# More staging slots, paired V stores, padded weight rows and a spread of casts and loads in the first stages of an attention and FFN kernel

### Which function is being tuned?

```python
# layernorm has no weights; eps 1e-5
a = layernorm(x)
q, k, v = a @ Wq + bq, a @ Wk + bk, a @ Wv + bv        # split in 16 heads of 64
attn = softmax(q @ k.T / sqrt(64)) @ v                  # within a sequence
x = x + layernorm(attn @ Wo + bo)
b = layernorm(x)
h = silu(b @ wg.T) * (b @ wu.T)                         # wg, wu, wd: int32 / 127
x = x + layernorm(h @ wd.T)
```

### What was edited?

- x tiles of blocks 0 to 4 use four slots (the two of xin, and the two of xr, which is not yet in use); all four are loaded first, ahead of the biases, and the first block's normalization is put in another order.
- K and Q tiles of blocks 0 to 4 are staged in eight slots that lie in ln3_t, and V tiles in three slots that lie in xf; both tiles are not yet in use by their owners, which wait for those stores.
- A V slot holds two neighbouring key tiles, in all blocks, and one store writes both: runs of 528 bytes in place of 264. Later V tiles have one such double slot in place of two single ones.
- Rows of the cast weights in DRAM are 2112 elements apart, 2048 of them used.
- In the prologue block 0 does all K before V, Q of block 0 comes last, and the loads of the Q weights wait for chunks 17 to 23. In block 0 Q of blocks 2 and 3 come first, then block 4.
- Four casts and four copies of weights go into the prologue; the rest of the casts come every 6.8 gaps (before: four at once, then every 6), the copies every 12 gaps (before: 8). The five first ring loads are at gaps 91 to 115 and the two xr loads at 106 and 112 (before: all at 104).

```diff
+NEK = 8
+NEV = 3
+NX4 = 20
+ROW = 2048 + 64
...
+    def take_kst(self, item):
+
+        early = resident(item[0], item[1])
+        k = 2 + self.nk[1] % NEK if early else self.nk[0] % 2
+        self.nk[early] += 1
+        self.kuses[k] += 1
+        self.kslot[item] = (k, self.kuses[k])
+
+    def take_vst(self, item):
+        early = resident(item[0], item[1])
+        k = 1 + self.nv[1] // 2 % NEV if early else 0
+        if item[3] % 2 == 0:
+            self.vuses[k] += 1
+        self.nv[early] += 1
+        self.vslot[item] = (k, self.vuses[k])
...
+def xin_slot(n):
+
+    if n < NX4:
+        return n % 4, n // 4 + 1, n - 4 if n >= 4 else None
+    use = NX4 // 4 + (n - NX4) // 2 + 1
+    return n % 2, use, n - 2 if n >= NX4 + 2 else n - 4
...
+    def ln1a_early(blk, t4):
+        def go():
+            p.take_st(p.add("ln1a", 4 * blk + t4))
+        return go, ()
+
+    def ln1b_early(blk, t4):
+        def go():
+            n = 4 * blk + t4
+            lnb_take(("ln1b", n), lnb_free(1))
+            p.add("ln1b", n)
+            xin_load(xin_next(n))
             ln1_tasks[blk][t4] = {"done": True}
         return go, ()
...
-    pro = t1_list(0) + kv_list(0)
+    pro = t1_list(0) + k_list(0) + v_list(0)
     for blk in range(1, 4):
         pro = spread(pro, t1_list(blk), len(pro) - 8, len(pro))
-        if blk == 1:
-            pro += q_list(0)
         pro += kv_list(blk)
+    pro += q_list(0)
     pro_end = q_list(1)
...
-            lay(t1_list(4), 2, 10)
-            lay(k_list(4) + q_list(4) + v_list(4), 10, 80)
-            lay(q_list(2) + q_list(3), 80, NGAP - 4)
+            t1 = t1_list(4)
+            lay(q_list(2) + q_list(3), 3, 45)
+            for t in range(4):
+                place.setdefault(19 + 6 * t, []).append(ln1a_early(4, t))
+                place.setdefault(21 + 6 * t, []).append(ln1b_early(4, t))
+                place.setdefault(24 + 6 * t, []).append(t1[t])
+            lay(k_list(4) + q_list(4) + v_list(4), 46, 112)
...
+    for n in range(4):
+        xin_load(n)
+    first = [(ln1a_early(0, t), ln1b_early(0, t)) for t in range(4)]
+    first[0][0][0]()
+    first[1][0][0]()
+    p.add("res", "k", 0)
...
     for n, c in enumerate(pro):
-        if n in (2, 30, 50):
-            ln1_start(1 + (2, 30, 50).index(n))
+        if n in (3, 24, 44):
+            ln1_start(1 + (3, 24, 44).index(n))
         c[0]()
         pump(1)
+        if c[1]:
+            chunk += 1
+            if chunk in (17, 19, 21, 23):
+                p.res_at[("res", "q", (chunk - 17) // 2)] = last_res[0]
+                p.add("res", "q", (chunk - 17) // 2)
+            if chunk >= 36 and chunk % 12 == 0:
+                item = late_casts.pop(0)
+                p.cast_after[item] = last_res[0]
+                p.add(*item)
+            if 24 < chunk <= 72 and chunk % 12 == 6:
+                p.add(*parks.pop(0))
...
-                if b == 0 and gap == 104:
+                if b == 0 and gap in (91, 97, 103, 109, 115):
+                    ring["free"].append(((gap - 91) // 6, None))
                     load_units()
-                    xr_load(0)
-                    xr_load(1)
-                if late_casts and (gap % 6 == 0 if b else gap < 4 or gap % 6 == 0):
+                if b == 0 and gap in (106, 112):
+                    xr_load((gap - 106) // 6)
+                if late_casts and 128 * b + gap >= 34 * (36 - len(late_casts)) // 5:
...
-                if parks and gap % 8 == 6:
+                if parks and gap % 12 == 5 and gap < 100:
                     p.add(*parks.pop(0))
...
-    WBF = {k: dram("w" + k + "_bf", [4, 128, 2048], BF16) for k in "kqvo"}
-    WBF["g"] = dram("wgu_bf", [NHC, 128, 2048], BF16)
+    WBF = {k: dram("w" + k + "_bf", [4, 128, ROW], BF16)[:, :, 0:2048] for k in "kqvo"}
+    WBF["g"] = dram("wgu_bf", [NHC, 128, ROW], BF16)[:, :, 0:2048]
...
+    def kst_ap(sl):
+        if sl < 2:
+            return kst[:, sl * 512:(sl + 1) * 512]
+        return ln3_t[:, (sl - 2) * 512:(sl - 1) * 512]
+
+    def vst_ap(sl):
+        return vst if sl == 0 else xf_bf[:, (sl - 1) * 8 * VW:sl * 8 * VW]
...
-                sl = plan.vno[item] % 2
-                kt = 4 * (blk % 4) + t4
+                if t4 % 2 == 0:
+                    continue
+                sl = plan.vslot[item][0]
+                kt = 4 * (blk % 4) + t4 - 1
                 p0 = (blk // 4) * NPAIR + 4 * n
-                dst = VD[p0:p0 + 4, :, kt * VW:(kt + 1) * VW].rearrange("j p c -> p j c")
+                dst = VD[p0:p0 + 4, :, kt * VW:(kt + 2) * VW].rearrange("j p c -> p j c")
```

More of the change, by code:

```diff
@@ L54, in __init__ @@
         self.cast_step = {}
[L55 to L58, removed]
+        self.cast_after = {}
+        self.kslot = {}
+        self.vslot = {}
+        self.kuses = [0] * (2 + NEK)
+        self.vuses = [0] * (1 + NEV)
+        self.nk = [0, 0]
+        self.nv = [0, 0]
     def add(self, *item):
@@ L77, in resident, with xin_next @@
     return kind in "kvq" and blk <= 4
+def xin_slot(n):
[3 more added lines that the diff above has]
+    return n % 2, use, n - 2 if n >= NX4 + 2 else n - 4
+def xin_next(n):
+    if n < NX4 - 4:
+        return n + 4
+    if n < NX4 - 2:
+        return n + 4
+    return n + 2 if n >= NX4 else None
 def make_plan(nseq):
@@ L122, in make_plan @@
     units_left = {}
-    ring = {"loaded": 0, "free": [(sl, None) for sl in range(RING)], "uses": [0] * RING}
+    ring = {"loaded": 0, "free": [], "uses": [0] * RING}
     def load_units():
@@ L162, in xin_load @@
     def xin_load(n):
-        if n < 4 * nblk:
+        if n is not None and n < 4 * nblk:
             p.add("xin", n)
@@ L189, in go @@
             p.add("ln1b", n)
-            xin_load(n + 2)
+            xin_load(xin_next(n))
+            ln1_tasks[blk][t4] = {"done": True}
+        return go, ()
+    def ln1a_early(blk, t4):
+        def go():
+            p.take_st(p.add("ln1a", 4 * blk + t4))
+        return go, ()
+    def ln1b_early(blk, t4):
[3 more added lines that the diff above has]
+            p.add("ln1b", n)
+            xin_load(xin_next(n))
             ln1_tasks[blk][t4] = {"done": True}
@@ L213, in go @@
             unit_done(key, item)
-            p.kno[item] = p.nk
-            p.nk += 1
+            p.take_kst(item)
             p.add(*item)
@@ L226, in go @@
                 unit_done(key, item)
-            p.vno[item] = p.nv
-            p.nv += 1
+            p.take_vst(item)
             p.add(*item)
@@ L427, in make_plan @@
             t1 = t1_list(b + 5)
+            t1_at = (104, 110, 116, 122) if b else (114, 118, 122, 126)
             for g, c in ((92, ln1a_now(b + 5, 0)), (93, ln1a_now(b + 5, 1)),
                          (94, ln1b_now(b + 5, 0)), (99, ln1a_now(b + 5, 2)),
-                         (104, t1[0]), (105, ln1b_now(b + 5, 1)),
-                         (110, t1[1]), (111, ln1b_now(b + 5, 2)), (112, ln1a_now(b + 5, 3)),
-                         (116, t1[2]), (117, ln1b_now(b + 5, 3)), (122, t1[3])):
+                         (t1_at[0], t1[0]), (t1_at[0] + 1, ln1b_now(b + 5, 1)),
+                         (t1_at[1], t1[1]), (t1_at[1] + 1, ln1b_now(b + 5, 2)),
+                         (112 if b else 121, ln1a_now(b + 5, 3)),
+                         (t1_at[2], t1[2]), (t1_at[2] + 1, ln1b_now(b + 5, 3)),
+                         (t1_at[3], t1[3])):
                 place.setdefault(g, []).append(c)
@@ L453, in make_plan @@
                 units_left[key] += 1
[L455 to L461, removed]
+    parks = [("park", k, u) for k in "kvq" for u in range(4)]
+    late_casts = ([("cast", "o", u) for u in range(4)] + [("cast", "g", u) for u in range(NHC)]
+                  + [("castd", u) for u in range(12)])
+    for n in range(4):
[4 more added lines that the diff above has]
+    p.add("res", "k", 0)
+    first[0][1][0]()
+    first[2][0][0]()
+    p.add("res", "k", 1)
+    first[1][1][0]()
+    first[3][0][0]()
+    p.add("res", "k", 2)
+    p.add("res", "k", 3)
+    first[2][1][0]()
     p.add("vobias")
@@ L464, in make_plan @@
         p.add("res", "v", u)
[L465 to L469, removed]
+    pro.pop(0)[0]()
+    first[3][1][0]()
+    chunk = 0
     for n, c in enumerate(pro):
-        if n in (2, 30, 50):
-            ln1_start(1 + (2, 30, 50).index(n))
+        if n in (3, 24, 44):
+            ln1_start(1 + (3, 24, 44).index(n))
         c[0]()
         pump(1)
+        if c[1]:
[9 more added lines that the diff above has]
+                p.add(*parks.pop(0))
     kv_load(0)
@@ L644, in build_program @@
     s_ring = [sem("ring_loaded%d" % i) for i in range(RING)]
-    s_xin = [sem("x_loaded%d" % i) for i in range(2)]
+    s_xin = [sem("x_loaded%d" % i) for i in range(4)]
     s_xr = [sem("xr_loaded%d" % i) for i in range(2)]
     s_xf = [sem("xf_loaded%d" % i) for i in range(2)]
-    s_kst = [sem("kq_stored%d" % i) for i in range(2)]
-    s_vst = [sem("v_stored%d" % i) for i in range(2)]
```

(69 more changed lines are left out.)

17 lines of the change are left out of this document (5 added, 12 removed).

### What does the profiler show before the change?

The page is one execution under the profiler, slowest core; times in us unless marked ns, Lnnn a source line. Parts: engine busy times, 40 slices in busy tenths (PEclk is TensorE's granted clock), DMA queues, the critical chain, the costliest instruction groups (busy, mean ns, idle before and its releaser), DMA issues.

```text
span 4429.6 us, 93853 instructions; the slowest of 8 cores (4414.3 to 4429.6 us)
## 1 busy us (share of the span) xinstructions
PE 4138.4 (93%) x34703; PEld 1994.1 (45%) x35328; DVE 1581.4 (36%) x2563; ACT 2496.1 (56%) x2881; POOL 328.9 (7%) x828
## 2 busy tenths in 40 slices
PE   6866899999999999999999999999999999999998
PEld 2333444444444444444444444444444444444444
DVE  2201333334333333433333333333434343434353
ACT  2365666565555656555565655656555666666621
POOL 1000100001010000100001010000101010101010
PEclk9988999999999999999999999999999999999999
DMA  7567874545555455554555555455554444444442
GB/s 154 125 159 171 204 202 161 176 156 191 166 166 173 151 177 170 167 172 162 166 168 180 165 178 162 151 184 154 172 164 150 150 147 150 147 150 147 140 138 100
DMA packets 296445, 716.06 MB, mean 162 GB/s; under 512 B 93568, under 2 KB 142720, under 8 KB 295552
## 3 DMA queue, kind: packets, MB, share of 16 engines
q1 hardware_dynamic: 291360, 682.21, 48.6%
q0 software_dynamic: 4640, 27.79, 4.4%
HBM read 613.43 MB, written 138.94 MB: 170 GB/s over the span
## 4 chain that ended last, share of the span: by engine, by line
PE 79%; DMA 5%; ACT 5%; issue 5%; DVE 4%; SPq 1%; POOL 1%; ACTq 0%; DVEq 0%; POOLq 0%
PE ps L899 28%; PE ps L913 12%; PE ps L936 10%; PE ps L961 10%; PE ps L861 8%; PE ps L874 4%; PE ps L888 4%; ACT e_t L1027 3%; DMA q_d<-kst 2%; DMA xin<-x 2%; ACT of_t L1018 1%; PE ps L837 1%; DMA v_d<-vst 1%; DVE bst L1037 1%; PE ps L972 1%
## 5 line engine op out<-in xcount | busy, mean ns | idle before, releaser
L1027 ACT ACTIVATE e_t<-ps 128x1024 bf16<-128x1024 f32 x2048 | 1982.7, 1022 | 1030.3 <-PE ps L936 1024.0
L899 PE MATMUL ps<-ln_t,ring 128*128 128x512 bf16 x5839 | 1395.3, 380 | 53.6 <-DVE th_t L1123 11.9
L899 PEld LDWEIGHTS ps<-ln_t,ring 128*128 128x128 bf16 x6144 | 548.1, 98 | 722.0 <-issue 167.3
L961 PEld LDWEIGHTS ps<-kv_t,e_t 128*128 128x128 bf16 x16384 | 625.3, 98 | 262.9 <-issue 87.6
L913 PE MATMUL ps<-wd_t,h_t 128*128 128x512 bf16 x2920 | 691.9, 379 | 16.6 <-issue 6.1
L961 PE MATMUL ps<-kv_t,e_t 128*128 128x65 bf16 x16384 | 672.5, 194 | 18.4 <-DVE at_t L1150 18.4
L936 PE MATMUL ps<-kv_t 64*128 64x512 bf16 x4096 | 630.3, 384 | 51.1 <-ACT e_t L1027 41.8
L1123 DVE SCALAR_TENSOR_TENSOR th_t<-th_t,ps 128x512 f32<-128x512 f32 x384 | 264.0, 687 | 845.7 <-ACT th_t L1012 845.6
L1012 ACT ACTIVATE th_t<-ps 128x512 f32<-128x512 f32 x384 | 229.4, 598 | 417.6 <-PE ps L899 400.7
L913 PEld LDWEIGHTS ps<-wd_t,h_t 128*128 128x128 bf16 x3072 | 275.5, 98 | 350.1 <-issue 66.9
L1135 DVE SCALAR_TENSOR_TENSOR h_t<-th_t,ps 128x512 bf16<-128x512 f32 x384 | 263.9, 687 | 434.4 <-PE ps L899 434.1
(11 more groups left out here) (55 smaller groups left out, 1989.6 us busy)
## 6 DMA issues: line engine op xcount, KB each, us to landing
ring<-wgu_bf SPq DMA_DIRECT2D x384, 512.0 KB, 4.4
kv_t<-v_d SPq DMA_DIRECT2D x128, 528.0 KB, 5.9
kv_t<-k_d SPq DMA_DIRECT2D x128, 512.0 KB, 4.1
xin<-x SPq DMA_DIRECT2D x64, 512.0 KB, 4.8
ring<-wo_bf SPq DMA_DIRECT2D x64, 512.0 KB, 3.8
xr<-x SPq DMA_DIRECT2D x64, 512.0 KB, 5.0
x_d<-xr SPq DMA_DIRECT2D x64, 512.0 KB, 3.3
xf<-x_d SPq DMA_DIRECT2D x64, 512.0 KB, 5.8
```

What stands on the lines that cost most here:

```text
L899: t = e.matmul(bank(plan.bank[item]), u[:, c0 + di * 128:c0 + di * 128 + 128], ln3_t[:, di * 512:(di + 1) * 512], start=(di == 0), stop=(d ...
L961: t = e.matmul(ps[:, o0:o0 + 65], e_t[:, e0:e0 + 128], kv_t[:, va:va + 65], start=(kt == 0 and qt == 0), stop=(kt == 15), skip_group_check ...
L1027: e.activation(e_t[:, sl * 1024:(sl + 1) * 1024], ps[:, 1024 * j:1024 * (j + 1)], AF.Exp, scale=0.125).then_inc(s_exp, 1)
```

### How long did it take before?

| | |
|---|---|
| time, median of 3 | 4430.34 us (4429.7 to 4433.92) |
| profiled execution, its own time | 4431.1 us |
| its span, slowest core | 4429.6 us (cores 4414.3 to 4429.6) |
| PE busy | 4138.4 us, 93% |
| ACT busy | 2496.1 us, 56% |
| DVE busy | 1581.4 us, 36% |
| PE over 40 slices, tenths | 6866899999999999999999999999999999999998 |
| PEclk over 40 slices, tenths | 9988999999999999999999999999999999999999 |
| DMA over 40 slices, tenths | 7567874545555455554555555455554444444442 |

### What did the forecast say?

With store waits gone, ScalarE was to bound block 0. Gains of 60 us in block 0, 10 in the prologue and some 10 in block 1 gave 4430 - 80 = 4350 us, range 4322 to 4390.

### What happened to the run time?

The kernel now needs 1.7% less time.

The changed kernel is faster: the ratio to the kernel before is 0.9829, with a 95% interval of 0.9803 to 0.9855, and two executions took 4356.96 and 4360.94 us, against 4429.7 to 4433.92 before.

What follows compares the result with a forecast made beforehand.

Steps and rivals of the forecast that it cites:

- TensorE is not the limit and stores end last: Prologue and attention of block 0: TensorE busy 166 of 250 us in block 0; stores hold 153 of first 680 us.
- 157 us of work on ScalarE: Block 0 without store waits: 128 exponentials of 1022 ns, 32 evictions of 687 ns, four copies of 1 us; 185 us expected.
- The reason given for block 0: Block 0: evictions wait for the store two before, with two staging slots each; without these waits 60 us off.
- the small term of the prologue: Prologue: loses 10 us of its x waits; the first load, its statistics and the weights stay.
- its term: Start of block 1: loses some 10 us of its waits for ring loads, which were 2.4% of 680 us.
- From block 2 on nothing: Block 2 and later: PE is over 96% busy, so nothing changes.
- The rival, the same bytes in less time and so longer transfers: Early stages: longer transfers, store waits return as x, kv and ring load waits; about 4440 us; slower given 0.03.

### Why was the prediction right, and where its reasons were not?

**The main cause.** The kernel became 1.7% faster because the early staging slots (eight for K and Q, three double ones for V) let evictions go on while stores land (for V this counts the pairing too, which halves the stores). With both put back to what they were and all else of the change kept, the kernel took 0.9986 (0.997 to 1.0002) of the time before; the median span of its cores in the traced execution was 4422.3 us, against 4426.0 before and 4349.4 with the whole change, and over all nine executions it was 4414 to 4423, with 4427 to 4435 for the kernel before on the same chip. So some 65 to 73 of the 77 us go when the staging goes. With casts, copies and ring loads put back to the old gaps and the rows of the weights unpadded, but all slots kept, it was 4368.4: 19 us are what spread and padding add, once the slots are there. What the whole new staging brings to the kernel before, with nothing else of the change, was not run (eight K and Q slots alone brought 20 us), nor was the pairing of V stores separated from their slots, nor the new order of the prologue undone.

**TensorE is not the limit and stores end last: right.** In the kernel before, stores of K, Q and V were 22.5% of the chain of the first 680 us. The evictions of its prologue waited for them like this (slowest core; us, times, longest):

```profile
ACT kst L1003 <- DMA k_d<-kst: 55.3, 12, 16.2
...
DVE vst L1074 <- DMA v_d<-vst: 30.6, 12, 5.4
...
ACT kst L1003 <- DMA q_d<-kst: 20.1, 8, 8.8
```

With the staging of before and the rest of the change, the evictions of K and Q in the prologue of the slowest core waited 92.9 us for K stores and 22.8 us for Q stores, those of V 80.1 us for V stores; in the changed kernel they wait for TensorE.

**The total and the stage: right in number, in part by luck.** The forecast was 4350 us, 0.982 of the time before; the measured ratio is 0.9829, and two executions took 4357 and 4361. Of the 80 us the prologue was to give 10, block 0 60 and block 1 10; they gave 19, 57 and -2, so the total fits because the errors of the prologue and of block 1 cancel. Block 0 was to go from 245 to 185 us; its median went from 242.8 to 186.0, which is in part luck too. The prediction had 157 us of work on ScalarE as what bounds block 0, and no term for the 28 us from there to 185. Of the 185.8 us on the slowest core ScalarE was busy 148.1 and TensorE 153.3, and ScalarE alone did not bound the stage: its chain runs over lines of TensorE to 62%, over the exponentials to 13%.

```profile
by line: PE ps L962 30.7%; PE ps L1037 14.0%; ACT e_t L1127 13.3%; PE ps L1062 11.4%; DMA v_d<-xf 7.4%; SPq L907 5.8%; PE ps L975 4.8%; DMA xin<-x 4.0%; issue 3.8%; PE ps L938 1.1%; SPq L858 0.8%; DVE at_t L1254 0.8%; DVE bst L1137 0.7%; PE
```

The work on the engines was to stay as it is. TensorE did the same work in 153.3 us in place of 166.5, at a granted clock of 0.97 in place of 0.85, and stood idle for 32.5 us in place of 77.5: of the 58 us of this core 13 are work done at the higher clock, 45 are idle time.

**The reason given for block 0 was right for a third of it, and the small term of the prologue was wrong.** The prediction put all 60 us of block 0 down to store waits that two slots each cause, and gave the prologue 10 us, of waits for x. It took the stores' share from one chain of 680 us. Read by stage, that chain has some 100 us of stores in block 0 (41.6% of 245 us) and 53 in the prologue (25.0% of 213.7 us); first the prologue, then block 0, before:

```profile
by line: DMA xin<-x 27.6%; PE ps L861 13.8%; PE ps L874 13.3%; DMA q_d<-kst 10.3%; DMA v_d<-vst 8.4%; DMA k_d<-kst 6.3%; issue 3.7%; ACT kst L1003 2.6%; DVE lnb L1060 2.0%; DVE bst L1037 2.0%; DVE bst L1038 1.7%; DVE vst L1074 1.7%; PE ps L
```

```profile
by line: DMA q_d<-kst 27.6%; PE ps L861 10.2%; DMA v_d<-vst 8.7%; ACT e_t L1027 8.1%; issue 5.5%; DMA k_d<-kst 5.3%; DMA xin<-x 5.1%; SPq L800 5.0%; PE ps L936 4.4%; PE ps L874 3.9%; SPq L765 3.1%; PE ps L961 3.0%; SPq L802 2.9%; ACT kst L1
```

What staging pays lies the other way round. Put back in the changed kernel, the staging costs 20 us in block 0 (186.0 to 205.9) and 49 in the prologue (188.9 to 237.5). The other 37 us of block 0 came with the rest of the change, the order of the work and the move of transfers, also while the old staging was in place (242.8 to 205.9); and in that state the prologue pays 30 us for it (207.7 to 237.5). In sum over prologue, block 0 and block 1 that part is worth 3 us by itself (689.4 to 686.6). It moves the waits from block 0 to the prologue, and the slots take them away there: with the old staging and the rest of the change, the evictions of block 0 waited only 34 us for stores where it had been 59 in the kernel before, those of the prologue 196 us where it had been 106, while the waits for x in the prologue fell from 67 to 13 (slowest cores). On the chain of block 0 stores were then 32.4% of 211 us, 68 us, in place of 102, so most of these 37 us were store waits too, but ones that went with the work and the transfers that moved, and not with the slots. What failed is the step from the chain of one kernel to the stage of the next: the chain's share of a store was taken as what block 0 would gain, while the change also moved work between the stages. That the DMA of block 0 carries less is seen in its bytes, before and after, with the queue view's line of its casts and weights:

```profile
DMA packets 16516, 40.68 MB, mean 167 GB/s; under 512 B 5883, under 2 KB 10979, under 8 KB 16099
...
q0 software_dynamic: 781, 13.01, 38.3%
```

```profile
DMA packets 15912, 33.14 MB, mean 178 GB/s; under 512 B 1599, under 2 KB 9671, under 8 KB 15891
...
q0 software_dynamic: 2448, 8.91, 33.0%
```

How the 37 us divide between fewer transfers and the order, with the old staging, was not measured; with the slots there, the spread is worth 11 us of block 0, spread and padding 17, the order -4, and four x slots -1 (the last within what the cores differ).

**The parts add up, nearly.** Two K and Q slots in the changed kernel cost 17 us of the prologue and 8.5 of block 0; V staged and stored as before cost 26 and 10; both together 49 and 20, where the sums are 43 and 18. Eight K and Q slots added to the kernel before took 12 and 15 us off, and 10 of these came back in block 1.

**Block 1: wrong, though its term came true.** It was to lose 10 us of waits for ring loads and became 2 us longer (238.9 to 241.0). Its chain before and after (slowest cores):

```profile
by line: PE ps L899 31.9%; PE ps L936 11.4%; PE ps L861 11.1%; PE ps L961 11.0%; DMA ring<-wk_bf 6.9%; PE ps L874 6.0%; issue 5.2%; PE ps L888 3.2%; ACT e_t L1027 2.3%; DVE xr L1093 1.1%; PE ps L837 1.0%; ACT th_t L1012 1.0%; DVE th_t L1123
```

```profile
by line: PE ps L1000 31.9%; PE ps L1037 10.6%; PE ps L1062 10.3%; PE ps L962 10.0%; DMA k_d<-kst 6.2%; PE ps L975 6.0%; issue 3.2%; DMA xin<-x 3.0%; DMA x_d<-xr 2.9%; DMA ring<-wk_bf 2.9%; PE ps L989 2.2%; ACT e_t L1127 1.7%; DVE xr L1194 1
```

Ring loads went from 6.9% of 239.5 us, 17 us, to 2.9% of 244, 7 us, which are the 10 us that were forecast. In their place came K stores of block 5, which have the two old slots, with 6.2%, 15 us, and x loads and x1 stores with 3% each: the wait passed from one transfer to another. The spread moved casts into this stage, but with the spread undone block 1 took 244.3 us and not less, so they are not shown to be the reason; what set the other transfers back stays open.

**From block 2 on nothing: right.** 265.5 and 265.2 us for block 2, 3467.8 and 3468.1 for the rest.

**The rival, the same bytes in less time and so longer transfers: longer they were, but no eviction waited for them.** The landing of K stores in the prologue, before and after (KB each, median us):

```profile
v_d<-vst SPq DMA_DIRECT2D x32, 132.0 KB, 5.2
k_d<-kst SPq DMA_DIRECT2D x32, 128.0 KB, 4.8
```

```profile
v_d<-xf SPq DMA_DIRECT2D x16, 264.0 KB, 6.0
k_d<-ln_t SPq DMA_DIRECT2D x32, 128.0 KB, 9.5
```

K stores take 9.5 us in place of 4.8, twice as long, and DMA is 0.80 busy in the prologue in place of 0.67. That the pressed bytes are the reason is not shown: with two K and Q slots in the changed kernel a K store of the prologue took 4.8 us again, at 0.75 busy, and with eight slots but spread and padding undone 7.1 us at 0.71, so the landing is not set by the share alone. Nor is it by the slots alone: with K, Q and V all staged as before in the changed kernel it was 6.6 us at 0.73. With eight slots a store has the time of eight evictions to land, and the evictions of K and Q in this prologue waited for TensorE alone.

**Long packets of the casts: no part while the spread is there.** In block 0 of the kernel before the data of the casts went in packets of 32768 bytes that took 3.7 us each (the mean over all 781 packets of that queue is 1.91 us, as 384 of them are of 4 bytes), with padded rows in packets of 4096 bytes and 0.45 us. With the padding alone undone they were of 32768 bytes and 3.5 us again, and block 0 stayed at 185.3 us against 186.0. The Trainium skill, page "DMA: Bandwidth & Descriptors", section "Queues, rings and completion order", says that an engine changes between queues only between packets; by that rule long packets hold up small stores. Whether they did is not seen in the time while spread and slots are there; only on top of the undone spread was the padding worth 6 us of block 0 (202.6 against 196.9, one traced execution of each, whose cores lie from 198.9 to 210.6 and from 193.7 to 200.3).

**Four x slots: little.** x loads were 27.6% of the chain of the prologue before (213.7 us on that core, so 59 us), yet with two x slots the changed kernel's prologue is only 6 us longer. Behind x stands another load: with two x slots x loads are 27% of the chain of the changed prologue, and with four the V weights hold 15.6% of it. And at its end TensorE stands still from 184.0 to 190.7 us, the last of it for the first load of K, Q and V, which waits for the stores of Q of block 0; these are now projected last but for Q of block 1, the 64 matmuls of the first line:

```profile
170.03 13.98 PE L962 MATMUL ps<-h_t,wd_t 128*128 128x512 bf16 x64
190.68 1.04 PE L1037 MATMUL ps<-kv_t 64*128 64x512 bf16 x4 [6.67 <-DMA kv_t<-v_d]
```

### What carries over to other kernels?

A share of the chain tells that a wait ends last, not in which stage its removal pays, above all when the same change also moves transfers between stages: undo each group of the change as a whole, and read the stages from a marker in the trace (here the first exponential of each block). More staging slots don't make transfers shorter: here K stores of the prologue took 9.5 us in place of 4.8, and no eviction waited for them. So slots are also what allows transfers to be moved into a stage that would otherwise wait: without them the same moves made the prologue 30 us longer. A change of many parts can hold one that costs: here the new order of block 0 seems to have taken 4 us, and the moves without the slots bought 3 us, or 13 by the medians of all executions.

### What did the runs show of the hardware that was not expected?

A cast of weights from DRAM to DRAM into rows that touch went in packets of 32768 bytes, 3.7 us each in block 0 of the kernel before and 3.5 us with the padding alone undone; with rows 128 bytes apart it went in packets of 4096 bytes, 0.45 us each. The bytes of that queue cost about the same either way (38.3% of 244 us for 13.01 MB, 33.0% of 186 us for 8.91 MB: 7.2 and 6.9 us of all 16 engines per MB).

A K store of 128 KB in the prologue had a median of 4.8 us to landing with two slots, at a DMA share of 0.67 (before) and of 0.75 (the changed kernel with two K and Q slots), 6.6 us with two at 0.73 (the changed kernel with all staging as before), 9.5 us with eight slots at 0.80 (after), and 7.1 us with eight at 0.71 (spread and padding undone). Neither the share of busy DMA time nor the number of slots orders these five alone.
